# A four-layer graph network on eight cores: the ninth slot's selection on GpSimd, one 128-row mask, and attention scores three tiles ahead of P V

**Profiler page.** How to read it: one execution, slowest core, us unless ns; L and a number is a source line. 1 busy time by engine, 2 the same in 40 slices (tenths; PEclk the granted TensorE clock), 3 DMA queues, 4 the chain that set the end, 5 groups by cost and what they waited for, 6 DMA issues and landing times.

```text
span 161.4 us, 2291 instructions; the slowest of 8 cores (159.0 to 161.4 us)
## 1 busy us (share of the span) xinstructions
PE 144.4 (89%) x780; PEld 106.3 (66%) x780; DVE 103.9 (64%) x273; ACT 80.7 (50%) x188; POOL 39.6 (25%) x52
## 2 busy tenths in 40 slices
PE   6997899999999979989889978999989999969930
PEld 5665783798875558766744414588868889848830
DVE  0079964499797865955966644835635788972183
ACT  3108596477754435537686655223538776022202
POOL 0042402205444560000066772030000644000000
PEclk9999975999999999999999999999999999999996
DMA  6999980000000019000000000000000000000001
GB/s 102 207 292 367 336 283 4 0 0 4 0 2 0 10 15 361 17 2 0 0 0 4 0 0 0 0 4 0 0 4 2 2 0 0 0 2 4 0 0 65
DMA packets 2880, 8.44 MB, mean 52 GB/s; under 512 B 352, under 2 KB 736, under 8 KB 2864
## 3 DMA queue, kind: packets, MB, share of 16 engines
q1 hardware_dynamic: 2576, 7.81, 15.5%
q10 hardware_dynamic: 288, 0.43, 1.4%
HBM read 7.97 MB, written 0.26 MB: 51 GB/s over the span
## 4 chain that ended last, share of the span: by engine, by line
PE 63%; DVE 20%; DMA 5%; ACT 5%; issue 3%; POOL 1%; SPq 1%; DVEq 1%; ACTq 0%
PE PS L414 11%; PE PS L791 6%; DMA HNAT<-in_h_nat 5%; PE PS L529 4%; PE PS L592 4%; PE PS L713 4%; PE PS L545 4%; PE PS L702 3%; PE PS L608 3%; PE PS L795 2%; PE PS L703 2%; PE PS L798 2%; PE PS L526 2%; PE PS L468 2%; PE PS L821 2%
## 5 line engine op out<-in xcount | busy, mean ns | idle before, releaser
L468 PE MATMUL PS<-ADJH,ONR 128*128 128x512 f32 x57 | 17.2, 426 | 0.3 <-DVE LN_V L295 0.2
L1037 ACT ACTIVATE arena<-PS,WT 128x64 f32<-128x64 f32 x56 | 12.2, 329 | 5.2 <-PE PS L798 5.2
L1367 DVE TENSOR_REDUCE NMX<-PS 128x1 f32<-128x1024 f32 x8 | 9.7, 1222 | 4.8 <-PE PS L703 4.7
L468 PEld LDWEIGHTS PS<-ADJH,ONR 128*128 128x128 f32 x57 | 10.0, 189 | 4.1 <-issue 1.3
L1083 POOL TENSOR_TENSOR arena<-arena,CC 128x512 f32<-128x512 f32 x8 | 8.3, 1042 | 14.7 <-DVE arena L1236 14.7
L994 ACT ACTIVATE arena<-PS,NMX 128x1024 f32<-128x1024 f32 x8 | 8.9, 1114 | 5.7 <-DVE NMX L1367 5.7
L545 PE MATMUL PS<-XWHL,ADJH 128*128 128x130 f32 x63 | 9.7, 300 | 0.9 <-ACT ADJH L870 0.7
L529 PE MATMUL PS<-TG,OH 128*128 128x128 f32 x72 | 10.1, 262 | 0.0
L713 PE MATMUL PS<-arena,AVN 128*64 128x512 f32 x32 | 8.6, 617 | 1.6 <-POOL AVN L1122 0.7
L545 PEld LDWEIGHTS PS<-XWHL,ADJH 128*128 128x128 f32 x63 | 8.7, 209 | 2.0 <-ACT ADJH L870 1.3
L529 PEld LDWEIGHTS PS<-TG,OH 128*128 128x128 f32 x72 | 9.6, 190 | 0.0
(11 more groups left out here) (270 smaller groups left out, 336.0 us busy)
## 6 DMA issues: line engine op xcount, KB each, us to landing
RAW<-in_adj_tr SPq DMA_DIRECT2D x8, 512.0 KB, 12.4
arena<-in_l_weights SPq DMA_DIRECT2D x1, 1536.0 KB, 8.8
arena<-in_h_tr SPq DMA_DIRECT2D x2, 256.0 KB, 8.1
WT<-in_weights SPq DMA_DIRECT2D x1, 386.0 KB, 9.8
CN<-in_consts ACTq DMA_DIRECT2D x1, 257.0 KB, 6.2
arena<-in_x_tr SPq DMA_DIRECT2D x1, 256.0 KB, 5.8
HNAT<-in_h_nat SPq DMA_DIRECT2D x1, 256.0 KB, 8.1
XN<-in_x_nat SPq DMA_DIRECT2D x1, 256.0 KB, 16.2
```

Source lines behind the costliest of these rows:

```text
L468: pe.matmul(PS[:, bank, :], ONR[:, :], ADJH[:, 0, 0:HALF], start=True, stop=True)
L1037: ins = act.activation(PR[t][:, HALF + d * F:HALF + (d + 1) * F], PS[:, YPAIR[t % len(YPAIR)][1], d * F:(d + 1) * F], ACT.Copy, scale=wt(W ...
L1367: dve.tensor_reduce(NMX[:, i:i + 1], s_banks(i), AX.XY, ALU.max, negate=True).then_inc(max_ready, 1)
```

**Timings so far.**

| What | Value |
|---|---|
| time of the slowest core, median of 3 | 162.44 us (162.15 to 163.67) |
| the profiled execution: its own time | 163.24 us |
| its span from first to last instruction, core 2 | 161.4 us |
| spans of the eight cores | 160.3, 159.0, 161.4, 159.5, 159.7, 159.9, 159.5, 159.7 us |
| mean granted TensorE clock of core 2 and of core 6 | 0.969 and 0.991 |
| busy, core 2: PE, PEld, DVE, ACT, POOL | 89%, 66%, 64%, 50%, 25% |
| chain that ended last: PE, DVE, DMA, ACT | 63%, 20%, 5%, 5% |
| granted clock 24 to 25 us, cores 0, 2, 3 | 0.50 |
| granted clock 24 to 25 us, the other five cores | 1.00 |
| end of the score and P V stage (last L713 on core 2) | 97.7 us |

**Reference program.**

```python
# layer 0, attention over hyperedges
h = x @ W
s = leaky_relu(h @ a_node, 0.2)
alpha = softmax(where(H.T > 0, s[:, None, :], -1e9), axis=-1)
agg = einsum('ben,bnf->bef', alpha, h)
beta = sigmoid((h @ a_gn)[:, None, :] + (agg @ a_ge)[:, :, None])
all_he = elu(beta * h + (1 - beta) * agg)          # per (edge, node)
se = tanh(elu(agg) @ fcW + fcb) @ av
coefs1 = softmax(where(H > 0, se[:, None, :], -1e9), axis=-1)
g = einsum('bne,benf->bnf', coefs1, all_he)
industry = (adj / deg) @ (x @ W_ind)
out = mix of industry and g by a softmax of tanh(. @ fcW + fcb) @ av
# layer 1
Q, K, V = x @ Wq + bq, x @ Wk + bk, x @ Wv
P = softmax(Q @ K.T, axis=1)                       # over the rows n
out = relu((P @ adj) @ V)
# layer 2: Chebyshev graph convolution with per-node weights (K = 3)
# layer 3: two rounds of relu((adj @ z) @ w)
x = layernorm(x + out)                             # after every layer
```

**Modification.**

- The constants' transfer moves from ScalarE's queue to SyncE's, as the fourth transfer there, behind the one of H by nodes (HNAT). Two of the 13 first clock-keeping multiplies are dropped.
- The mask HMR is made in one instruction of 128 rows, behind the second subtraction on LGN, where before its first 64 rows were made ahead of the maximum over the logits and the other 64 behind XWHL. TensorE's multiply with the triangle waits for it, and the six clock-keeping multiplies and the `agg` products stand behind that multiply in TensorE's order.
- The ninth slot's OH is made by GpSimd and not by VectorE.
- ScalarE takes the exponential of the hyperedge features (AEX) ahead of TG's rounding, and VectorE makes HE1 ahead of the AGM steps. Two single `keep_clock` multiplies are added ahead of `industry([2])` and `industry([3])`.
- In the second layer the scores run three tiles ahead of `weighted`; the values are multiplied and copied out in two halves; the second half of K is finished later; the first scores wait for each half of Q on its own.
- The layer norm's factor takes two dependent steps behind the square root where it took three, with scaled constants (4/F, 4 EPS).

Left out of the diff: the declaration of the semaphore `oh_pool` and GpSimd's wait for each half of the values.

```diff
@@ -29,7 +29,7 @@
-WARM_START, WARM_WS, WARM_MAX, WARM_EXP, WARM_HE = 13, 1, 3, 6, 4
+WARM_START, WARM_WS, WARM_MAX, WARM_EXP, WARM_HE = 11, 1, 3, 6, 4
@@ -298,7 +298,7 @@
             act.wait_ge(ln_var, nth + 1)
-            act.activation(LN_D[:, :], LN_V[:, :], ACT.Sqrt, bias=CN[:, C_EPS:C_EPS + 1], scale=1.0 / F).then_inc(ln_dev, 1)
+            act.activation(LN_D[:, :], LN_V[:, :], ACT.Sqrt, bias=CN[:, C_EPS:C_EPS + 1], scale=4.0 / F).then_inc(ln_dev, 1)
@@ -314,16 +314,18 @@
             dve.wait_ge(ln_var, nth + 1)
-            link(dve, dve.tensor_scalar(LN_B[:, :], LN_V[:, :], 1.0 / F, EPS, ALU.mult, ALU.add))
+            link(dve, dve.tensor_scalar(LN_B[:, :], LN_V[:, :], 4.0 / F, 4.0 * EPS, ALU.mult, ALU.add))
             mark(dve.reciprocal(LN_A[:, :], LN_B[:, :]))
...
             dve.wait_ge(ln_dev, nth + 1)
-            link(dve, dve.tensor_tensor(LN_A[:, :], LN_D[:, :], LN_A[:, :], ALU.mult))
-            link(dve, dve.scalar_tensor_tensor(LN_B[:, :], LN_A[:, :], -0.5, LN_D[:, :], ALU.mult, ALU.mult))
-            link(dve, dve.scalar_tensor_tensor(LN_Y[:, :], LN_B[:, :], 1.5, LN_A[:, :], ALU.add, ALU.mult))
+            mark(dve.reciprocal(LN_B[:, :], LN_D[:, :]))
+            mark(dve.tensor_tensor(LN_A[:, :], LN_D[:, :], LN_A[:, :], ALU.mult))
+            dve.wait_ge(dstep, dn[0])
+            link(dve, dve.tensor_tensor(LN_Y[:, :], LN_A[:, :], LN_B[:, :], ALU.add))
@@ -433,6 +435,10 @@
+        def values_at(t):
+            at = (t % HT + (HT if t < HT else 0)) * F
+            return PS[:, 6 if t < HT else 7, at:at + F]
@@ -443,6 +449,7 @@
                 sp.dma_start(HNAT[:, :, :].rearrange("p t e -> p (t e)"), h_nat).then_inc(hn_in, 16)
+                sp.dma_start(CN[:, :], consts).then_inc(cn_in, 16)
                 sp.dma_start(HM[E:P, :], h_tr[E:P, :]).then_inc(ht2_in, 16)
@@ -519,7 +526,10 @@
                         pe.wait_ge(z_done, j - 1)
-                    pe.wait_ge(oh_ready, j + 1)
+                    if j < SLOTS - 1:
+                        pe.wait_ge(oh_ready, j + 1)
+                    else:
+                        pe.wait_ge(oh_pool, 1)
                     at = 2 * (j % 2)
@@ -580,14 +590,19 @@
                 pe.matmul(PS[:, 6, P:2 * P], wt(W_FC, P, F), HET[:, :], start=True, stop=True).then_inc(fce_ready, 1)
+                keep_clock(1, 0)
                 industry([2])
...
                 pe.matmul(PS[:, 6, 320:321], THE[:, :], wt(W_AV, 1), start=True, stop=True).then_inc(se_ready, 1)
+                keep_clock(1, 0)
                 industry([3])
...
                 for j in range(SLOTS):
-                    pe.wait_ge(oh_ready, j + 1)
+                    if j < SLOTS - 1:
+                        pe.wait_ge(oh_ready, j + 1)
+                    else:
+                        pe.wait_ge(oh_pool, 1)
                     for h in range(2):
@@ -690,15 +705,18 @@
                 def scores(i):
-                    if i < 2:
+                    if i == 0:
                         pe.wait_ge(k_out, 1)
-                        pe.wait_ge(q_out, 2)
                     if i == 2:
...
                         pe.wait_ge(p1_ready, i - 2)
+                    if i == HT:
+                        pe.wait_ge(k_out, 2)
                     for h in range(2):
+                        if i == 0:
+                            pe.wait_ge(q_out, h + 1)
                         pe.matmul(s_banks(i)[:, h, :], KHL[:, tile(i)], QH[:, half(h)], start=True, stop=False)
@@ -714,18 +732,28 @@
+                def values(h):
+                    if h == 0:
+                        pe.wait_ge(feat_A, A_X1 + 1)
+                        pe.wait_ge(bo_out, 1)
+                    else:
+                        pe.wait_ge(feat_D, A_X1 + 1)
+                        pe.wait_ge(k_out, 2)
+                    for t in tiles(h):
+                        ins = pe.matmul(values_at(t), AVF[:, tile(t)], wt(W_V, F), start=True, stop=True)
+                    ins.then_inc(avn_sum, 1)
                 scores(0)
+                values(0)
                 scores(1)
-                pe.wait_ge(feat_A, A_X1 + 1)
-                pe.wait_ge(feat_D, A_X1 + 1)
-                pe.wait_ge(k_out, 2)
-                for t in range(NT):
-                    ins = pe.matmul(PS[:, 7, t * F:(t + 1) * F], AVF[:, tile(t)], wt(W_V, F), start=True, stop=True)
-                ins.then_inc(avn_sum, 1)
-                for i in range(2, NT + 2):
-                    if i < NT:
-                        scores(i)
-                    weighted(i - 2)
+                scores(2)
+                for i in range(NT):
+                    if i + 3 < NT:
+                        scores(i + 3)
+                    if i == 1:
+                        values(1)
+                    weighted(i)
                 pe.wait_ge(o_copied, 1)
@@ -857,7 +885,6 @@
                 act.dma_start(WT[:, 0:W_EARLY], weights[:, 0:W_EARLY]).then_inc(early_in, 16)
-                act.dma_start(CN[:, :], consts).then_inc(cn_in, 16)
@@ -894,8 +921,8 @@
                 act.wait_ge(tt_ready, 1)
+                act.activation(AEX[:, :], TT[:, F:2 * F], ACT.Exp, bias=minus_one).then_inc(aex_done, 1)
                 act.activation(TG[:, :], TT[:, :], ACT.Copy).then_inc(tg_high, 1)
-                act.activation(AEX[:, :], TT[:, F:2 * F], ACT.Exp, bias=minus_one).then_inc(aex_done, 1)
                 act.wait_ge(heT_ready, 1)
@@ -979,9 +1006,9 @@
                     act.activation(QH[:, half(h)], PS[:, 4 + h, :], ACT.Identity, bias=wt(W_BQ, 1)).then_inc(q_high, 1)
-                k_high_part(1)
                 act.wait_ge(spread_sum, 2 * A_X1 + 1)
                 act.activation(AVF[:, half(0)], PS[:, 0, :], ACT.Copy).then_inc(feat_A, 1)
+                k_high_part(1)
@@ -1068,6 +1095,8 @@
                 pool.tensor_tensor(HPL[:, :, :], HN, bits(HPH[:, :, :]), ALU.subtract).then_inc(hp_low, 1)
+                pool.wait_ge(pc_ready, 1)
+                pool.tensor_scalar(OH[:, SLOTS - 1, :], PC, float(SLOTS), None, ALU.is_equal).then_inc(oh_pool, 1)
                 pool.tensor_scalar(HNAT[:, :, :], HNAT[:, :, :], 0.0, None, ALU.is_gt).then_inc(deg_ready, 1)
@@ -1149,7 +1178,6 @@
                 link(dve, dve.tensor_scalar(LIM[0:E, :], HM[0:E, :], 0.0, OUT_E, ALU.is_le, ALU.mult))
-                dve.tensor_scalar(HMR[0:E, :], HM[0:E, :], 0.0, None, ALU.is_gt).then_inc(hm_ready, 1)
                 dve.wait_ge(s_ready, 2)
@@ -1167,12 +1195,12 @@
                 dve.tensor_tensor(LGN, LGN, PS[:, 6, 384:384 + E].unsqueeze(1).broadcast_to([P, NT, E]), ALU.subtract).then_inc(lg_ready, 1)
+                dve.wait_ge(ht2_in, 16)
+                dve.tensor_scalar(HMR[:, :], HM[:, :], 0.0, None, ALU.is_gt).then_inc(hm_ready, 1)
                 dve.wait_ge(high, S_XW + 1)
...
                                   bits(XWHL[:, :, 0:F]).rearrange("p (a t) f -> p a t f", t=2), ALU.subtract).then_inc(low, 1)
-                dve.wait_ge(ht2_in, 16)
-                link(dve, dve.tensor_scalar(HMR[E:P, :], HM[E:P, :], 0.0, None, ALU.is_gt))
+                dve.wait_ge(hm_ready, 1)
                 dve.wait_ge(cum_ready, 1)
@@ -1185,11 +1213,11 @@
                 select(0)
+                dve.wait_ge(aex_done, 1)
+                dve.scalar_tensor_tensor(HE1[:, :], AEX[:, :], 1.0, TT[:, F:2 * F], ALU.min, ALU.max).then_inc(he_ready, 1)
                 link(dve, dve.tensor_scalar(AGM[:, :], TT[:, F:2 * F], -1.0, None, ALU.add))
...
                 link(dve, dve.tensor_tensor(AGM[:, :], AGM[:, :], wt(W_GE, F), ALU.mult))
-                dve.wait_ge(aex_done, 1)
-                dve.scalar_tensor_tensor(HE1[:, :], AEX[:, :], 1.0, TT[:, F:2 * F], ALU.min, ALU.max).then_inc(he_ready, 1)
                 dve.wait_ge(tg_high, 1)
@@ -1200,7 +1228,8 @@
                 dve.tensor_tensor(TSD[F:P], TS[F:P, :].unsqueeze(1).broadcast_to([F, SLOTS, 2]), bits(TSD[F:P]), ALU.subtract).then_inc(tsb_ready, 1)
-                for j in range(3, SLOTS):
+                for j in range(3, SLOTS - 1):
                     select(j)
@@ -1354,7 +1383,6 @@
                                              ALU.add, ALU.subtract).then_inc(q_out, 1)
-                k_low_part(1)
                 dve.wait_ge(spread_sum, 2 * A_X1 + 2)
@@ -1366,15 +1394,23 @@
+                def values_out(h):
+                    dve.wait_ge(avn_sum, h + 1)
+                    dve.tensor_copy(AV[:, h * HT:(h + 1) * HT, :], nodes(PS[:, 7 if h else 6, :])[:, (0 if h else HT):(HT if h else NT), :]).then_inc(av_out, 1)
                 largest(0)
+                values_out(0)
                 largest(1)
-                dve.wait_ge(avn_sum, 1)
-                dve.tensor_copy(AV[:, :, :], nodes(PS[:, 7, :])).then_inc(av_out, 1)
                 for i in range(NT):
...
                     dve.reciprocal(RZ[:, i:i + 1], ZZ[:, i:i + 1]).then_inc(rz_ready, 1)
+                    if i == 0:
+                        k_low_part(1)
+                    if i == 2:
+                        values_out(1)
```

(11 more changed lines are left out.)

**After the run.** The edit hardly moved the run time (-0.41%).

| | before | after |
|---|---|---|
| time of the slowest core, median of 20 runs | 162.74 us | 161.81 us |
| ratio of the fast executions | | 0.9959, 95% interval 0.9940 to 0.9978 |
| the profiled execution: its own time | 163.24 us | 162.51 us |
| its span, slowest core | 161.4 us (core 2) | 160.7 us (core 7) |

A forecast was written before the change was run, and what follows sets the result against it. TensorE, busy 89% of the span, was taken as the bound, with gains only where it waits or runs at low clock. 1.9 + 0.9 + 1.2 - 0.2 + 0.4 = 4.2 us gave 158.2 us, range 156.4 to 160.4.

The forecast's parts named there:

- Second layer: P V products: scores three ahead remove about 1.1 us idle, first maximum some 0.6 us sooner; 1.9 us gained in all.
- Layer norms: Four layer norms: one dependent step less, about 0.1 us each; 0.4 us gained for four.
- The lead of the hyperedge chain: Ahead of the 18 OH multiplies: GpSimd's select removes a 0.6 us comparison, earlier exponential and HE1 about 0.5; 0.9 us taken.
- The clock: Slot multiplies: two added multiplies may hold the clock on cores 0, 2 and 3, worth 1.9 us; 1.2 us counted.
- The head: Before the `agg` products: HNAT about 0.9 us earlier, eaten by clock-keeping and triangle multiplies behind the mask; 0.2 us lost.
- strongest way to a slower kernel: HNAT no earlier, `agg` 1.1 us later, low clock costs 2.3 us, second layer gives only 1.5 us; about 164.3 us.

The follow-up runs named there:

- the first layer's part alone: Kernel before plus constants' transfer, one mask, GpSimd's ninth slot, earlier exponential and HE1, changed clock-keeping multiplies; second layer and norms as before: 164.85 against 162.71 us.

**Why the prediction was wrong.**

**The main cause.** The gain of the second layer is mostly given back in the first one. The change makes the edge mask in one piece behind the last step on the logits; TensorE waits 1.6 to 3.1 us for it, on four of eight cores falls to 1.2 GHz, and has six clock-keeping multiplies in front of the `agg` products when it arrives. With the first layer's part alone on the kernel before, the time rose by 1.5% (ratio 1.0152); with the second layer's part alone it fell by 1.0% (0.9899). With the whole change but the mask made in two parts as before, and four unused multiplies in a later wait, it fell by 2.2% (0.9780, 159.16 us), against 0.4% (0.9959, 161.81 us) for the change as it is. That difference is 1.8% or 2.9 us, most of the 3.6 us by which the forecast was off (161.8 against 158.2 us).

**Second layer: right.** Forecast were 1.9 us from three scores ahead and the earlier first maximum. Alone this part gave 1.0%, 1.6 us. The idle time ahead of the P V products went from 1.6 to 0.4 us. On the slowest core the last tile's maximum, exponential and scaled values take 3.2 us from start to end (1.24 + 1.21 + 0.41 us and the gaps between them); three earlier groups of P V products of 1.01 us each now cover all but the last 0.4 us.

**Layer norms: right in size, by the traces alone.** Forecast was about 0.1 us each; no run has this part by itself. In the chains of the slowest cores the first norm's stretch from the centring (L312) to the first scaled piece went from 0.93 us (67.78 to 68.71) to 0.79 us (69.77 to 70.56), and the last one's from 0.93 to 0.80 us.

**The lead of the hyperedge chain: wrong.** Forecast were 0.9 us, from moving one comparison of 0.6 us to GpSimd and from making the exponential and HE1 earlier. The 18 slot multiplies took 4.18 us on a full-clock core before and 4.18 us after, 232 ns each: they are paced by TensorE and not by VectorE's comparisons, so a comparison less frees nothing in them. By the Trainium skill, "TensorE: Matmul & The Clock Gate", section "Wait — 56ns, not 53.3ns?", back-to-back multiplies of 512 columns start 215.7 ns apart at 2.4 GHz; the traces' 232 ns is close to it. On the cores at full clock the slot multiplies began at 22.6 to 22.9 us before and at 23.1 to 23.7 us after. Part of that is a later `agg` result, and part is a longer way from it: 6.4 us from the result to the first slot multiply before, 6.7 us after. In that stretch GpSimd spends 2.79 us on the ninth slot, and VectorE's steps beside it took 1.03 us (0.19 before) and, for slot 0's select, 1.45 us (0.69 before). With the mask in two parts, or with the six multiplies moved ahead of it, slot 0's select took 0.68 us and the way was 6.0 us: there about 0.4 us of the forecast lead did come. No run leaves the ninth slot alone on VectorE, so it is not shown that GpSimd's step is what stretched the others.

**The clock: wrong, and this is the largest miss.** Forecast were 1.2 us from two added multiplies that would hold the clock in the slot multiplies. The clock is full there now: cores 0, 2 and 3 stood at 0.50 for part of 22 to 28 us before, none does after. With the second layer's part alone two of eight cores still fell there and with the first layer's part alone none did, so it seems to be something in the first layer's part that holds it; that the two multiplies do is not shown, since no run leaves them out alone. But in the same program TensorE was given an emptier stretch ten microseconds earlier, and four cores fell to 1.2 GHz there. Core 5 at low clock and core 4 at full clock differ by 0.9 us at the LGN step (12.5 and 11.6 us), by 3.6 us when the `agg` result is read (20.0 and 16.4 us), by 3.0 us at the slot multiplies (26.1 and 23.1 us), and by the same 3.0 us at the end (160.1 and 157.1 us). Between these two cores the delay of the head goes to the end in full.

**The head: wrong in size.** Forecast were 0.2 us lost, since the earlier transfer would pay for the multiplies in the way. The transfer did its share: HNAT's step on GpSimd starts 7.3 to 8.8 us on seven cores, where it was 9.1 to 10.4 us. With the constants' transfer put back on the other queue the kernel took 163.05 us, as long as the kernel before (ratio 1.0000). But the `agg` products began at 15.0 to 18.6 us where they had begun at 14.2 to 14.9 us. The prediction named this very mechanism as its strongest way to a slower kernel, with 1.1 us for the late start and 2.3 us for the fall of the clock; its sum took 0.2 us for the late start and nothing for the fall, with no reason given for the nothing. The rows that it worked from have no wait of this length at this place. With the six multiplies moved into that wait, no core fell in it, and a full-clock core began the slot multiplies 2.0 us sooner.

**What stays open.** How the 2.9 us divide between the late `agg` products, the low clock and the stretched steps of VectorE was not measured. The parts alone (about 1.6 us down, 2.5 us up, some 0.5 us down from the norms) sum to 0.4 us slower where the whole is 0.7 us faster; the intervals of the two parts just about cover that. The four filling multiplies were never added to the change as it is; there TensorE has no wait at that place (its transposes follow without idle time), so little is to be expected of it, but it wasn't tried. One core's late HNAT (10.4 us) was seen in one execution, and its cause was not looked for; core 5 had its HNAT at 7.9 us and still spans 160.1 us, so the late one is worth 0.6 us of the slowest core's span there.

**What to carry to other kernels.**

- When a producer is moved later, look at what TensorE does while it waits and at what stands behind that wait in its own order: multiplies that only keep the clock belong ahead of the wait, not behind it. Moved there they left the clock at full on all eight cores up to 26 us, though six cores then fell at a later wait.
- On several cores the slowest sets the time, and the clock falls on some cores only. Read spans and clock for each core: here a core that kept its full clock through the first 34 us gained 2.4 us and the metric 0.7 us.
- A real speed-up can open a new wait downstream. With the mask in two parts the kernel was 1.1% slower than before; with four unused multiplies in the wait of up to 1.2 us that had come up, 2.2% faster.
- Work moved to an engine with time to spare is not free. GpSimd took 2.79 us for a comparison that takes VectorE 0.6 to 0.7 us, and in the changed kernel two of VectorE's own steps beside it took longer than before (1.45 against 0.69 us, 1.03 against 0.19 us).

**What the runs showed of the hardware that was not expected.**

- Short waits were followed by long low stretches. With the mask in two parts, waits of 0.77 and 1.15 us at 26 us were followed by 0.50 up to about 42 us, while six other cores with 0 to 0.65 us there stayed at 1.00. With the six multiplies moved, a core with 0.62 us fell too, and two cores with 0.35 and 0.37 us did not. The wait alone does not decide it: in the changed kernel, cores with the same wait of 1.63 us at the mask were found at either clock.
- The low stretch ran through fully busy time: TensorE was busy 15.0 of 15.0 us from 28 to 43 us at a mean clock of 0.55. The early fall, from about 14 us, lasted 3 to 8 us.
- A core at 1.2 GHz through such a stretch lost somewhat less than the halved clock alone would take: it spans 161.6 us against 155.9 to 157.8 us, 4 to 6 us, where 13 us at half clock do the work of 6.5 us. Why was not looked at.
